# One maximum over two heads, a score ring of three banks, and fewer load and shift transfers

## The diff under test

In a2 one reduce takes the maxima of two heads from two PSUM banks at once (32 reduces of 1024 columns for 64 of 512 in a unit). The looks now have two pairs of banks instead of three single ones, and the scores a ring of three banks instead of four fixed ones, so that a step's four heads go through ScalarE as three groups (a pair and two singles) instead of two pairs. In a1 reduces, banks and groups stay. In both, EARLY goes from 3 to 4, the transposed maxima take one turn in the order of looks, and the places of the looks between the scores move a little. Queries and keys lie in DRAM by head, feature and part, so that half of a tile is loaded by one transfer for three parts: 17 loads for a unit instead of 25. The shift rows go by two transfers with strided rows instead of four. At the start the loads of units 2 and 3 are issued behind the first shift instead of ahead of it.

```diff
-SIX = ((0, 0), (0, 1), (1, 0), (1, 1), (0, 2), (2, 0))
+PARTS = 3
+NEAR = (0, 0, 1), (1, 2, 2)
...
-        self.q2 = dram("q2", [3, H * D2, TOK], BF16)
+        self.q2 = dram("q2", [H, D2, 3, TOK], BF16)
...
-    looks = [(l, i, c, r) for l in range(SL) for i in range(QB) for c in range(TPB) for r in range(2)
+    HALVES = ((0,), (1,)) if causal else ((0, 1),)
+    TURNS = 3 if causal else 2
+    RING = 4 if causal else 3
+    looks = [(l, i, c, rs) for l in range(SL) for i in range(QB) for c in range(TPB) for rs in HALVES
              if not causal or c * TILE < (i + 1) * P]
...
-    EARLY = 3
+    EARLY = 4
...
+    order = list(range(LPS // 2)) + [TURN] + list(range(LPS // 2, NL))
+    due = [order[j * LPS:(j + 1) * LPS] for j in range(L)]
+    due[-1].append(order[-1])
...
+    def groups(s):
+
+        if RING == 4:
+            return (0, 1), (2, 3)
+        return ((0,), (1, 2), (3,)) if s % 3 == 2 else ((0, 1), (2,), (3,))
...
-    scores = pr.bank[:, 0:4, :]
-    acc = pr.bank[:, 4, :]
-    look = pr.bank[:, 5:8, :]
-
-    nload = 4 * len(SIX) + 1
+    scores = pr.bank[:, 0:RING, :]
+    acc = pr.bank[:, RING, :]
+    look = pr.bank[:, RING + 1:8, :]
+
+    nload = 2 * 2 * (len(NEAR[0]) + 1) + 1
...
+    def score_bank(u, s, x):
+        return (HQ * (u * L + s) + x) % RING
...
+            for of, slots, near, each in ((q, Q[g], NEAR[0], True), (k, K[g], NEAR[1], not causal)):
+                heads = of[g * HQ:(g + 1) * HQ, :, :, tok].rearrange("(l r) d s t -> r d s l t", r=2)[r] if each else \
+                    of[g, :, :, tok].unsqueeze(2)
+                for n, part in enumerate(near):
+                    first = r * HALF + n * width
+                    sp.dma_start(slots[0][first:first + width, :, :], heads[:, part]).then_inc(sem, 16)
+                first = r * HALF + (0 if causal else len(near) * width)
+                sp.dma_start(slots[-1][first:first + PARTS * width, :, :],
+                             heads.rearrange("d s l t -> (d s) l t")).then_inc(sem, 16)
...
-        for g in range(1, UPB):
-            load(sp, 0, g)
+        load(sp, 0, 1)
...
-                for r in range(2):
-                    for x, part in ((0, top_hi[g]), (1, top_lo[g])):
-                        row = r * HALF + R + x
-                        sp.dma_start(Q[g][-1][row:row + 1, :, :].rearrange("o l (i q) -> o (l i) q", q=P),
-                                     part[r * SL * QB:(r + 1) * SL * QB, :]).then_inc(shift_in[g].sem, 16)
+                for x, part in ((0, top_hi[g]), (1, top_lo[g])):
+                    sp.dma_start(Q[g][-1][R + x::HALF, :, :].rearrange("r l (i q) -> r (l i) q", q=P),
+                                 part[:]).then_inc(shift_in[g].sem, 16)
 
             shift(0, 0)
+            for g in range(2, UPB):
+                load(sp, 0, g)
...
+                if len(rs) == 2:
+                    dve.tensor_reduce(peak[:, :, l, i, c], look[:, at:at + 2, 0:n], AX.X, ALU.max).then_inc(look_read.sem, 1)
...
+                    if GROUPS == 3:
+                        score(b, g, s, 2)
+                    for v, m in soon[:LPS // 2]:
+                        use(v, m)
                     if s < L - 1 or more:
                         score(*ahead, 0)
-                    if at:
-                        look_for(*at[:2], at[2] + first, at[2] + 3)
+                    for v, m in soon[LPS // 2:LPS - LPS // 4]:
+                        use(v, m)
                     if s < L - 1 or more:
                         score(*ahead, 1)
-                    if at:
-                        look_for(*at[:2], at[2] + 3, at[3])
+                    for v, m in soon[LPS - LPS // 4:]:
+                        use(v, m)
```

More of the change, by code:

```diff
@@ L134, in __init__ @@
         self.minus = dram("minus", [2, HQ * S], BF16)
-        self.q1 = dram("q1", [3, E, TOK], BF16)
-        self.k1 = dram("k1", [3, KVH * D1, TOK], BF16)
-        self.q2 = dram("q2", [3, H * D2, TOK], BF16)
-        self.k2 = dram("k2", [3, H * D2, TOK], BF16)
+        self.q1 = dram("q1", [H, D1, 3, TOK], BF16)
+        self.k1 = dram("k1", [KVH, D1, 3, TOK], BF16)
+        self.q2 = dram("q2", [H, D2, 3, TOK], BF16)
+        self.k2 = dram("k2", [H, D2, 3, TOK], BF16)
         self.v1 = dram("v1", [B, KVH, P, S // P, D1 + 1], F32)
@@ L644, in attention @@
     SETS = 2 if causal else 1
-    EACH = len(SIX) // SETS
-    R = EACH * width
+    R = 2 * PARTS * width // SETS
     SL = HQ // 2
@@ L657, in attention @@
     assert NL == LPS * L
-    EARLY = 3
-    AHEAD = EARLY * LPS
-    GROUPS = 2
+    EARLY = 4
     TURN = -1
[L663 to L666, removed]
-    place_of = {use: n for n, use in enumerate(uses)}
+    order = list(range(LPS // 2)) + [TURN] + list(range(LPS // 2, NL))
+    due = [order[j * LPS:(j + 1) * LPS] for j in range(L)]
+    due[-1].append(order[-1])
+    uses = [(u - 1 if m == TURN else u, m) for u in range(B * UPB + 1) for m in order
+            if (u > 0 if m == TURN else u < B * UPB)]
+    place_of = {use: n for n, use in enumerate(uses)}
+    def groups(s):
+        if RING == 4:
+            return (0, 1), (2, 3)
+        return ((0,), (1, 2), (3,)) if s % 3 == 2 else ((0, 1), (2,), (3,))
+    GROUPS = len(groups(0))
     def sb(n, shape, dt=F32):
@@ L697, in attention @@
     loaded = [signal(f"loaded{g}", 16 * nload, B) for g in range(UPB)]
-    shift_in = [signal(f"shift_in{g}", 64, B, credit=1) for g in range(UPB)]
+    shift_in = [signal(f"shift_in{g}", 32, B, credit=1) for g in range(UPB)]
     qk_done = signal("qk_done", GROUPS * L, B * UPB)
@@ L720, in after, with freed, due_in, at_start @@
         return (b, g + 1) if g < UPB - 1 else (b + 1, 0)
-    def look_bank(u, m):
[L723 to L731, removed]
+    def freed(u, s, x):
+        s, x = (s, x - RING) if x >= RING else (s - 1, x - RING + HQ)
+        if s < 0:
+            u, s = u - 1, s + L
+        n = [n for n, items in enumerate(groups(u * L + s)) if x in items][0]
+        return exp_done.at(u, GROUPS * s + n + 1)
+    def score_bank(u, s, x):
+        return (HQ * (u * L + s) + x) % RING
+    def look_bank(u, m):
+        return len(HALVES[0]) * (place_of[u, m] % TURNS)
+    def due_in(u, s):
+        v = u + (2 if s >= L - EARLY else 1)
+        return [use for use in ((v - 1 if m == TURN else v, m) for m in due[(s - (L - EARLY)) % L]) if use in place_of]
+    def at_start():
+        return [use for j in range(EARLY) for use in ((0 if m == TURN else 1, m) for m in due[j])]
     def load(sp, b, g):
@@ L758, in preload @@
         for g in range(UPB):
-            for r in range(2):
-                sp.dma_start(K[g][-1][r * HALF + R:r * HALF + R + 2, :, :].rearrange("x l t -> x (l t)"),
+            for x in range(2):
+                sp.dma_start(K[g][-1][R + x::HALF, :, :].rearrange("r l t -> r (l t)"),
                              pr.minus[:, 0:KL * S]).then_inc(filled.sem, 16)
-        for g in range(1, UPB):
-            load(sp, 0, g)
+        load(sp, 0, 1)
     def invert(dve, u):
@@ L852, in unit @@
                     act.wait_ge(pv_done.sem, pv_done.at(u, s - 1))
-                    for n in range(GROUPS):
+                    for n, items in enumerate(groups(u * L + s)):
+                        at = score_bank(u, s, items[0])
                         act.wait_ge(qk_done.sem, qk_done.at(u, GROUPS * s + n + 1))
-                        act.activation(prob[s % 2][:, 2 * n:2 * n + 2, off:], scores[:, 2 * n:2 * n + 2, off:],
+                        act.activation(prob[s % 2][:, items[0]:items[-1] + 1, off:], scores[:, at:at + len(items), off:],
                                        ACT.Exp, scale=scale).then_inc(exp_done.sem, 1)
@@ L875, in _, with peaks, summits, rows @@
             dve.wait_ge(cleared.sem, cleared.at(0, 3))
[L877 to L891, removed]
+            def peaks(u, m):
+                l, i, c, rs = looks[m]
+                at = look_bank(u, m)
+                n = min(TILE, (i + 1) * P - c * TILE) if causal else TILE
+                dve.wait_ge(look_done.sem, look_done.at(u, m + 1))
+                if m == 0:
+                    dve.wait_ge(topped.sem, topped.at(u - 1, 1))
+                if len(rs) == 2:
+                    dve.tensor_reduce(peak[:, :, l, i, c], look[:, at:at + 2, 0:n], AX.X, ALU.max).then_inc(look_read.sem, 1)
+                else:
+                    dve.tensor_reduce(peak[:, rs[0], l, i, c:c + 1], look[:, at, 0:n], AX.X, ALU.max).then_inc(look_read.sem, 1)
+            def summits(u):
                 dve.wait_ge(look_read.sem, look_read.at(u, NL))
                 dve.tensor_reduce(top[:], peak[:].rearrange("p r l i c -> p (r l i) c"), AX.X, ALU.max).then_inc(topped.sem, 1)
-            def rows(b, g):
-                u = b * UPB + g
+            def rows(u):
+                b, g = divmod(u, UPB)
                 dve.wait_ge(turned.sem, turned.at(u, 1))
-                dve.wait_ge(shift_in[g].sem, shift_in[g].at(b - 1, 64))
```

(90 more changed lines are left out.)

17 lines of the change are left out of this document (8 added, 9 removed).

## The program it belongs to

```python
# x: (4, 1024, 256), 16 query heads
h = layernorm(x) * (1 + ca) + sa
x = x + ga * attn1(h)          # causal, head width 16, 4 key/value heads, rope
h = layernorm(x) * (1 + cb) + sb
x = x + gb * ffn(h)
# ffn: a second attention, not causal, 16 heads, width 8:
#   attn = softmax(Q[..., :8] @ K.T / sqrt(8)); then a router and the two best of 8 experts
```

## Where the time went without the edit

| what | value |
|---|---|
| median of three runs | 1882.01 us (1876.67 to 1885.99) |
| the profiled execution's own time | 1877.49 us |
| its span | 1875.7 us |
| TensorE matmuls busy | 1593.9 us, 85% |
| VectorE busy | 1418.6 us, 76% |
| ScalarE busy | 1117.9 us, 60% |
| VectorE's share of the chain that ended last | 34%, of it the row maxima 32% |
| second attention, steady part, 1005 to 1400 us | VectorE busy 392.73 us, TensorE 378.19 us, ScalarE 311.34 us of 395 us |

### One profiled run, no edit

The page is one execution under the profiler, slowest core; times in us unless marked ns, Lnnn a source line. Parts: engine busy times, 40 slices in busy tenths (PEclk is TensorE's granted clock), DMA queues, the critical chain, the costliest instruction groups (busy, mean ns, idle before and its releaser), DMA issues.

```text
span 1875.7 us, 32902 instructions
## 1 busy us (share of the span) xinstructions
PE 1593.9 (85%) x12240; PEld 687.0 (37%) x12240; DVE 1418.6 (76%) x2804; ACT 1117.9 (60%) x1474; POOL 262.4 (14%) x291
## 2 busy tenths in 40 slices
PE   6773899999999889899999999999999762699991
PEld 2331444444444357511111111111111320588881
DVE  5983687788888447799999999999997140355556
ACT  2540565666666734407777777777778610587770
POOL 2333300000000012000000000000000047344341
PEclk9985799999999999959999999999999876799996
DMA  3449432322322257440211111221100338377767
GB/s 122 123 140 310 142 96 52 69 60 64 72 57 42 65 169 246 119 103 12 39 29 28 31 29 32 38 35 28 31 8 11 120 131 309 110 247 249 250 210 285
DMA packets 200592, 202.07 MB, mean 108 GB/s; under 512 B 98466, under 2 KB 158904, under 8 KB 196468
## 3 DMA queue, kind: packets, MB, share of 16 engines
q1 hardware_dynamic: 179692, 164.76, 31.8%
q0 software_dynamic: 8768, 28.98, 4.2%
q10 hardware_dynamic: 11976, 6.26, 1.3%
HBM read 124.99 MB, written 74.39 MB: 106 GB/s over the span
## 4 chain that ended last, share of the span: by engine, by line
DVE 34%; PE 10%; DMA 5%; POOL 3%; issue 3%; ACT 2%; SPq 1%; DVEq 0%; POOLq 0%; ACTq 0%
DVE a_peak L887 32%; POOL xs L1608 3%; PE bank L2036 3%; DMA p_b<-b 2%; DMA ys<-p_y,p_to 2%; ACT a_prob L855 2%; PE bank L2037 1%; PE bank L955 1%; PE bank L1029 1%; PE bank L2022 1%; PE bank L2023 1%; PE bank L2024 1%; DVE p_pair L1999 1%; DVE p_pair L2001 1%; DVE p_pair L1997 0%
## 5 line engine op out<-in xcount | busy, mean ns | idle before, releaser
L887 DVE TENSOR_REDUCE a_peak<-bank 128x1 f32<-128x512 f32 (+3 forms) x1792 | 1009.1, 624 | 118.9 <-PE bank L955 97.3
L855 ACT ACTIVATE a_prob<-bank 128x1024 f32<-128x1024 f32 (+3 forms) x896 | 790.7, 933 | 402.1 <-PE bank L985 215.5
L955 PE MATMUL bank<-a_K,a_Q 48*128 48x512 bf16 (+3 forms) x1792 | 568.7, 378 | 36.2 <-DVE bank L874 8.1
L985 PE MATMUL bank<-a_Q,a_K 50*128 50x512 bf16 (+7 forms) x2560 | 512.5, 356 | 53.3 <-issue 28.9
L1029 PE MATMUL bank<-a_prob,a_V 128*9 128x512 f32 (+4 forms) x3584 | 433.9, 556 | 1.0 <-ACT a_prob L855 0.6
L955 PEld LDWEIGHTS bank<-a_K,a_Q 48*128 48x128 bf16 x1792 | 150.1, 94 | 619.9 <-DVE a_peak L887 542.5
L985 PEld LDWEIGHTS bank<-a_Q,a_K 50*128 50x128 bf16 (+1 forms) x2560 | 134.2, 94 | 106.6 <-ACT a_prob L855 38.0
L2036 PE MATMUL bank<-p_weights,p_hidden 128*128 128x512 f32 x368 | 133.2, 394 | 0.7 <-DVE p_hidden L1971 0.7
L1900 POOL DMA_INDIRECT ys<-p_y,p_to x92 | 93.9, 1021 | 140.0 <-DVE p_y L1979 128.0
L960 PE MATMUL bank<-ident,mask_qk 64*128 64x64 bf16 x1024 | 113.2, 195 | 0.0
L960 PEld LDWEIGHTS bank<-ident,mask_qk 64*128 64x128 bf16 x1024 | 92.3, 99 | 34.8 <-issue 4.6
(11 more groups left out here) (232 smaller groups left out, 1402.5 us busy)
## 6 DMA issues: line engine op xcount, KB each, us to landing
p_weights<-wcat SPq DMA_DIRECT2D x23, 1536.0 KB
a_Q<-q SPq DMA_DIRECT2D x192, 64.0 KB
a_K<-k SPq DMA_DIRECT2D x384, 32.0 KB
q<-p_part SPq DMA_DIRECT2D x24, 384.0 KB, 3.2
p_x<-in_L_attn_x SPq DMA_DIRECT2D x16, 512.0 KB, 6.0
wcat<-pre_cut POOLq DMA_DIRECT2D x8, 1024.0 KB, 5.2
p_pair<-ys SPq DMA_DIRECT2D x16, 512.0 KB, 10.5
a_Q<-q SPq DMA_DIRECT2D x192, 32.0 KB
```

Source lines behind the costliest of these rows:

```text
L855: act.activation(prob[s % 2][:, 2 * n:2 * n + 2, off:], scores[:, 2 * n:2 * n + 2, off:], ACT.Exp, scale=scale).then_inc(exp_done.sem, 1)
L887: dve.tensor_reduce(peak[:, r, l, i, c:c + 1], look[:, at, 0:n], AX.X, ALU.max).then_inc(look_read.sem, 1)
L955: mm = pe.matmul(look[:, at, 0:n], Q[g][0][rows, l, i * P:(i + 1) * P], K[g][0][rows, l % KL, c * TILE:c * TILE + n], start=True, stop=not ...
L985: mm = pe.matmul(scores[:, x, off:], K[g][e][rows, x // 2 % KL, kb * P:(kb + 1) * P], Q[g][e][rows, x // 2, t * TILE + off:(t + 1) * TILE] ...
```

## On the chip

The kernel now needs 2.4% less time.

The changed kernel takes 1836.93 us (median of four runs, 1834.98 to 1837.67) against 1881.45 us for the kernel before, a ratio of 0.9764 with a 95% interval of 0.9744 to 0.9785: 2.4% faster. The profiled execution has a span of 1834.7 us against 1875.7.

The account below looks back on a forecast made before the run. It took TensorE to bound the first attention and VectorE to set the second's pace. With the second about even apart from its prologue, 1882 - 26 - 13 - 2 = 1841 us, stated as 1840, range 1808 to 1868.

Parts of the forecast that it names:

- The long wait at the start: Start of the first attention: two loads moved behind the first shift remove most of TensorE's 28.9 us wait, 26 us off.
- The later waits for shift rows: Later units of the first attention: 13 of the 17.6 us that TensorE waits for shift rows go.
- the earlier step and the fewer transfers: First attention, later units: maxima ready one step earlier and two transfers for four, together 13 us off.
- The step of the second attention: Second attention: product, score and exponential over three banks take 2.4 us, some 0.05 us less a step, 13 over 240.
- The reduce of two heads: Second attention, VectorE: a reduce of 1024 columns takes 1.15 us, a step's two 2.30, 0.17 us less.
- 13 less 5: Second attention: 13 us gained over 240 steps, some 5 us lost as turned maxima take one of two look places.
- The last unit: Last unit of the second attention, which has no looks: some 8 us longer.
- the prologue: Prologue of the second attention: saves 2 us.
- The way to a slower kernel: Second attention: ring stretches each step to 2.75 us, 72 us lost against some 40 gained, 1914 us; chance of slower 0.06.

## Looking back

### Why the prediction came out

The main cause of the 44.5 us is that the first attention no longer stands still for its shift rows, the two rows of the query tile that carry the turned maxima and that SyncE writes by DMA. It has two parts. About half comes from the start, where the first sums now come 21.4 us earlier: the first shift had been queued behind the loads of three units. Putting the old order back into the changed kernel costs 14 us (1850.7 us against 1836.9), and the new order alone gives the kernel before 17 us (1865.0 against 1882.0). The other half, 22.7 us, comes from the later units, whose rows now land in time: with four shift transfers and three early steps (EARLY = 3) put back together, the kernel takes 1875.1 us, while either of the two alone leaves it at 1837.5 (four transfers, four steps) or 1832.4 (two transfers, three steps). This shows the cause and not its size, as 1875.1 is 38 us above the changed kernel, more than the later units had gained.

Point by point:

- **The long wait at the start, 26 us expected.** TensorE's one wait of 28.9 us fell to 2.8, which is 26 us. The first sums were copied out 21.4 us earlier, not 26, mostly because the maxima themselves were ready at 158.8 us instead of 155.2 in the profiled execution. That difference is not put down to the change: over the profiles of this study the first reduce came between 130.2 and 134.0 us, at 134.0 also in the kernel before with the order alone changed, and at 130.7 in the changed kernel with four shift transfers. The prediction laid the whole wait to the loads ahead of the shift. Their issue ended at 167.2 us, and until 177.4 us SyncE issued eight stores that stood behind them and also ahead of the shift; moving the loads let these go earlier too. The order alone made the first sums 16.6 us earlier and left 8.6 us of wait. The rest came with the fewer transfers: with the old order but 17 loads a unit and two shift transfers, the shift went out at 170.8 us instead of 177.4.
- **The later waits for shift rows, 13 us expected.** This term was too small: from first to last copy of sums the first attention became 22.7 us shorter. Of this, 15.7 us are idle time of TensorE (30.4 to 14.7) and 7.0 us busy time (441.1 to 434.1). The sum took off 13 of the 17.6 us of waits, of which 0.4 was left, and put the clock at nothing. Behind a wait of 1.11 us the granted clock went to 0.50 for some 6 us, and it fell at three more of the fifteen waits, 27.2 us at half clock in all; in the changed kernel it is 1.00 from the second unit on, where the waits are gone. The Trainium skill, "TensorE: Matmul & The Clock Gate", section "HAM oscillation — how this bites in real kernels", describes a kernel whose clock falls because TensorE keeps waiting for DMA; this trace agrees for these four waits, and behind the other eleven, one of 1.73 us among them, the clock stayed at 1.00.
- **What ends the later waits.** The prediction named the earlier step and the fewer transfers as if they added up. They do not: each is enough, and only both undone bring the waits back (25.7 us). The Trainium skill, "DMA: Bandwidth & Descriptors", section "Rules for kernel authors", advises one transfer instead of two for disjoint halves of the partitions; the 0.55 to 0.59 us that each issue of shift rows took here agree with the advice. It is worth 43 us with three early steps (1875.1 against 1832.4 us), and nothing once the rows are a step early (1837.5 against 1836.9).
- **The step of the second attention, 2.4 us expected from the loop of product, score and exponential over three banks.** Measured 2.37 and 2.47 us, against 2.47 before. The reduce of two heads was expected at 1.15 us and took 1.134 us where VectorE ran free, 2.27 us a step; the loop used up most of that gain, as forecast: the last unit, in which VectorE has no reduces to do, goes at the same 2.37 to 2.47 us. The forecast's arithmetic does not fit together here, since 2.47 less 2.4 us over 240 steps is 17 us and 0.05 us a step is 12, where it wrote 13. The fifteen units before the last took 604.4 us against 609.2, 4.8 us less, where 13 less 5 (for the turned maxima, which now have to take one of two look places) were expected.
- **The last unit, 8 us longer, and the prologue, 2 us shorter.** The last unit became 7.3 us longer (30.5 to 37.8 us), since without looks it had gone at ScalarE's pace (busy 29.2 of 30.5 us) and now goes at the loop's. The reduces of the prologue went from 38.35 to 36.28 us. The second attention as a whole is 1.4 us longer than before; with the old banks, reduces and exponentials put back the kernel took 1838.0 us, the same.
- **The way to a slower kernel, a step of 2.75 us through the ring.** It did not come: ordinary steps took 2.37 or 2.47 us, those with a copy of sums 2.62, and only two at the turned maxima of a unit more, 3.32 and 2.80 us, against one of 3.44 before.

The total, 1840 us expected and 1836.9 measured, is as close as it is by luck, because misses went in opposite directions: 5 us too much at the start, 10 us too little in the later units, and some 5 us not foreseen behind them (2.2 us between the attentions, 3.4 in the second).

### What to carry to other kernels

Before sizing a compute change, look for waits that end on a small transfer, and ask what its issuing queue had to issue first: here moving the loads of two units behind one such transfer was worth 14 to 17 us, and a rewrite of the bounding stage's reduces was worth nothing. Where TensorE is the full engine, price a short wait by its length and by the granted clock that may follow it. When the fullest engine of a loop is relieved, walk the loop that is left (buffers freed, score, exponential, product) before counting the relief as time; a unit that runs without the relieved engine's work, like the last one here, shows its pace.

### What the runs showed of the hardware

- A stop of TensorE of 1.11 us, in a stretch where it had run at 1.00, was followed by at least 5.9 us at a granted clock of 0.50. Not every such stop did it: in the same kernel a stop of 1.73 us left the clock at 1.00, and in the kernel with four transfers and three early steps seven waits from 400 to 620 us were 1.2 us each in the mean, and the clock stayed at 1.00 until 520 us and fell after that. What tells the two apart these runs do not show.
- SyncE's issue of one load mostly took 0.42 to 0.51 us. In the kernel before it took 0.9 to 1.6 us from 133.7 to 145 us, where the DMA engines moved 269 GB/s, and 0.42 to 0.51 us again from 150 to 167 us, where they moved 296 to 354 GB/s. So their load alone does not explain the slow issues, and what does these runs do not show.
- Back to back at the start of the second attention, 64 reduces over one PSUM bank of 512 columns took 38.35 us, and 32 over two banks, 128x2 out of 128x1024, took 36.28 us: 1.134 us against twice 0.599, so joining two saved 0.06 us.
